# Layer-0 aggregation in half-block rounds of nine tiles, with nine gather slots and columns from register words

### What does this kernel compute?

```python
def _rgcn_conv(x, edge_index, edge_type, basis, comp, root, bias):
    W = jnp.einsum('rb,bde->rde', comp, basis)
    h = jnp.einsum('nd,rde->nre', x, W)
    msg = h[src, edge_type]
    seg = dst * R + edge_type
    sums = jax.ops.segment_sum(msg, seg, num_segments=n * R)
    cnt = jax.ops.segment_sum(jnp.ones((msg.shape[0],), msg.dtype), seg, num_segments=n * R)
    mean = sums / jnp.maximum(cnt, 1.0)[:, None]
    return mean.reshape(n, R, -1).sum(axis=1) + x @ root + bias
...
h = jax.nn.relu(_rgcn_conv(layernorm(x), edge_index, edge_type, basis0, comp0, root0, bias0))
h = jax.nn.relu(_rgcn_conv(h, edge_index, edge_type, basis1, comp1, root1, bias1))
```

### What was edited?

In layer 0 TensorE's loop makes 196 turns of half a block instead of 98 of a block. Each turn takes nine tiles from nine fixed slots; the other nine slots are used by layer 1 alone. Every tile, the first and the last of a block too, takes its columns from a register word, three words a half, of which the third holds one field. Three products with a column of zeros open the PSUM groups before the first half. The last tile's gather, left out where a block has none, has a semaphore of its own, whose count is loaded in every turn; GpSimd raises it once before the loop with one gather into a slot that layer 0 does not use. Layer 1 keeps whole blocks, but reads the new words, five a block where there were four. The diff, cut to its core (the semaphores' starting counts and the callers' arguments are left out):

```diff
 FIELDS, FIELD = 4, 6
-WORDS = (TILES - 2) // FIELDS
+HALF = TILES // 2
+HWORDS = -(-HALF // FIELDS)
+WORDS = 2 * HWORDS
...
-        def summed(eng, G, h, back=0):
-            eng.wait_ge(used[TILES - 1], G * 2 + (START + h + 1 - back))
+        def summed(eng, layer, G, h, back=0):
+            if layer == 1:
+                eng.wait_ge(used[TILES - 1], (G - PAIRS) * 2 + (2 * START + h + 1 - back))
+            elif not isinstance(G, int) or G > 0 or h >= back:
+                eng.wait_ge(freed[HALF - 1], G * 4 + (START + 2 * (h + 1 - back)))
...
                                       in_=a.rearrange("(p c) -> p c", c=CAP),
                                       in_offset=bass.IndirectOffsetOnAxis(ap=start_i[0:BLOCKS, 0:1], axis=1)).then_inc(win_in, 16)
-            def gather(layer, h, k):
-                gp.indirect_dma_start(out=slot[:, k, :], out_offset=None, in_=table[layer],
-                                      in_offset=bass.IndirectOffsetOnAxis(ap=idx[:, h, k:k + 1], axis=0)).then_inc(gathered[k], 16)
-            def gathers(layer, G):
-                blocks = [gp.snap(G * 2 + (START + h)) for h in range(2)]
+            def gather(layer, h, k, place, done):
+                gp.indirect_dma_start(out=slot[:, place, :], out_offset=None, in_=table[layer],
+                                      in_offset=bass.IndirectOffsetOnAxis(ap=idx[:, h, k:k + 1], axis=0)).then_inc(done, 16)
+            def gathers(layer, p):
+                G = p + layer * PAIRS
                 for h in range(2):
-                    n = blocks[h]
                     gp.wait_ge(idx_in[h], G * 48 + 48)
                     for k in range(TILES):
+                        half, j = divmod(k, HALF)
                         if k % RUN == 0:
-                            gp.wait_ge(used[k + RUN - 1], n)
+                            if layer == 0:
+                                gp.wait_ge(freed[j + RUN - 1], p * 4 + (START + 2 * h + half))
+                            else:
+                                gp.wait_ge(used[k + RUN - 1], p * 2 + (2 * START + h))
                             plain()
                         if k < TILES - 1:
-                            gather(layer, h, k)
-                    with gp.If(gp.value_load(last_tile[0:1, bass.ds((G - layer * PAIRS) * 2 + h, 1)], min_val=0,
-                                             max_val=1)):
-                        gather(layer, h, TILES - 1)
+                            if layer == 0:
+                                gather(0, h, k, j, landed[j])
+                            else:
+                                gather(1, h, k, k, gathered[k])
+                    with gp.If(gp.value_load(last_tile[0:1, bass.ds(p * 2 + h, 1)], min_val=0, max_val=1)):
+                        if layer == 0:
+                            gather(0, h, TILES - 1, HALF - 1, landed_last)
+                        else:
+                            gather(1, h, TILES - 1, TILES - 1, gathered[TILES - 1])
             def general_sums(layer):
...
             with gp.Else():
+                gp.wait_ge(idx_in[0], 48)
+                gather(0, 0, 0, HALF, landed_last)
                 with gp.Fori(0, PAIRS) as p:
...
                 gp.wait_ge(parts_out, 16 * PAIRS)
-                with gp.Fori(PAIRS, 2 * PAIRS) as p:
+                for q in freed.values():
+                    gp.wait_ge(q, START + 2 * BLOCKS)
+                with gp.Fori(0, PAIRS) as p:
                     gathers(1, p)
...
                                                in1=base[:, k:k + 1], op0=ALU.add, op1=ALU.min))
-            field = base[:, 1:TILES - 1].rearrange("p (w j) -> p w j", j=FIELDS)
-            ch.link(v.tensor_copy(word, field[:, :, FIELDS - 1]))
+            halves = base.rearrange("p (h j) -> p h j", h=2)
+            words = word.rearrange("p (h w) -> p h w", h=2)
+            field = halves[:, :, 0:HALF - 1].rearrange("p h (w j) -> p h w j", j=FIELDS)
+            v.tensor_copy(words[:, :, HWORDS - 1], halves[:, :, HALF - 1])
+            packed = words[:, :, 0:HWORDS - 1]
+            ch.link(v.tensor_copy(packed, field[:, :, :, FIELDS - 1]))
             for j in range(FIELDS - 2, -1, -1):
-                ch.link(v.scalar_tensor_tensor(out=word, in0=word, scalar=float(1 << FIELD), in1=field[:, :, j],
-                                               op0=ALU.mult, op1=ALU.add))
+                ch.link(v.scalar_tensor_tensor(out=packed, in0=packed, scalar=float(1 << FIELD),
+                                               in1=field[:, :, :, j], op0=ALU.mult, op1=ALU.add))
             v.tensor_copy(word_i, word)
...
             v.tensor_copy(last_tile[:, :], C[0:1, P:P + BLOCKS])
-            ch.link(v.tensor_scalar(last_count[:, 0, :], C[0:1, 2 * P:2 * P + BLOCKS], 16.0, None, ALU.mult))
-            v.tensor_scalar(last_count[:, 1, :], C[0:1, 2 * P:2 * P + BLOCKS],
-                            C[0:1, 2 * P + BLOCKS - 1:2 * P + BLOCKS], 16.0, ALU.add, ALU.mult)
+            counted = C[0:1, 2 * P:2 * P + BLOCKS]
+            v.tensor_scalar(last_count[:, :], counted, 16.0, None, ALU.mult)
+            v.memset(last_half[:, 0:1, 0:1], 16 * START)
+            v.tensor_scalar(last_half[:, 1:BLOCKS, 0], C[0:1, 2 * P:2 * P + BLOCKS - 1], float(START), 16.0, ALU.add,
+                            ALU.mult)
+            ch.link(v.tensor_scalar(last_half[:, :, 1], counted, float(START), 16.0, ALU.add, ALU.mult))
             v.tensor_scalar(general_i[:, :], C[0:1, 0:1], float(E), None, ALU.is_lt).then_inc(general_known, 1)
...
                         last = t.transpose(S[f][:, at], sums_sb[h][:, q, f * P:(f + 1) * P], ident[:, :])
-                last.then_inc(used[TILES - 1], 1)
+                if layer == 0:
+                    last.then_inc(freed[HALF - 1], 2)
+                else:
+                    last.then_inc(used[TILES - 1], 1)
...
+            def word_register(part, w):
+                word = pe.alloc_register(f"word{next(loads)}")
+                pe.reg_load(word, off_words[0:1, part, w:w + 1])
+                return word
+            def columns(word, field):
+                col = bass.RuntimeValue.of_register_unchecked(word, min_val=0, max_val=1 << 27)
+                col = (col >> (FIELD * field)) & (SLOTS - R)
+                return bass.ds(col.with_bounds(min_val=0, max_val=TOP), COLS)
+            off_words = off[:, :, :].rearrange("a h (f w) -> a (h f) w", f=2)
+            hot_halves = hot[:, :, :, :].rearrange("p h (f j) c -> p (h f) j c", f=2)
+            def half_block(m):
+                n = m >> 1
+                pe.wait_ge(sc_ready, n + START)
+                pe.wait_ge(hot_ready, n + 1)
+                with pe.If((m & 1) == 0):
+                    for z in (C, *S):
+                        t.matmul(z[:, 0:1], ones_b[:, :], zero_b[:, :], start=True, stop=False, skip_group_check=True)
+                part = bass.ds(m & 3, 1)
+                full = pe.snap(m * 16 + 16, min_val=16)
+                for j in range(HALF):
+                    if j % FIELDS == 0:
+                        word = word_register(part, j // FIELDS)
+                    at = columns(word, j % FIELDS)
+                    oh = hot_halves[:, part, j, :]
+                    pe.wait_ge(landed[j], full if j < HALF - 1 else n * 16 + 16)
+                    if j == HALF - 1:
+                        pe.wait_ge(landed_last, pe.value_load(last_half[:, :, :].rearrange("a n f -> a (n f)")[
+                            0:1, bass.ds(m, 1)], min_val=16, max_val=32 * BLOCKS))
+                    t.matmul(C[:, at], ones_b[:, :], oh, start=False, stop=(j == HALF - 1), skip_group_check=True)
+                    for f in range(HALVES):
+                        for q in range(PARTS):
+                            last = t.matmul(S[f][:, at], slot[:, j, q * D + f * P:q * D + (f + 1) * P], oh,
+                                            start=False, stop=(j == HALF - 1 and q == PARTS - 1),
+                                            skip_group_check=True)
+                    if j % RUN == RUN - 1:
+                        last.then_inc(freed[j], 1)
             class Block:
...
-                def __init__(self, layer, n, h=None):
-                    b = n - layer * BLOCKS
-                    static = isinstance(n, int)
-                    self.layer, self.k = layer, 0
-                    self.one = bass.ds(b & 1, 1) if h is None else slice(h, h + 1)
-                    self.at = slice(b, b + 1) if static else bass.ds(b, 1)
-                    pe.wait_ge(sc_ready, n + START)
-                    pe.wait_ge(hot_ready, n + 1)
-                    self.full = 16 * n + 16 if static else pe.snap(n * 16 + 16, min_val=16)
+                def __init__(self, p, h):
+                    b = p * 2 + h
+                    self.h, self.k = h, 0
+                    self.at = slice(b, b + 1) if isinstance(b, int) else bass.ds(b, 1)
+                    pe.wait_ge(sc_ready, b + (BLOCKS + START))
```

(88 more changed lines are left out.)

### Where does the old version spend its time?

The page is one execution under the profiler, slowest core; times in us unless marked ns, Lnnn a source line. Parts: engine busy times, 40 slices in busy tenths (PEclk is TensorE's granted clock), DMA queues, the critical chain, the costliest instruction groups (busy, mean ns, idle before and its releaser), DMA issues.

```text
span 5979.8 us, 119596 instructions
## 1 busy us (share of the span) xinstructions
PE 4202.9 (70%) x38119; PEld 3496.9 (58%) x38120; DVE 2997.1 (50%) x6579; ACT 996.0 (17%) x2518; POOL 3282.3 (55%) x3374
## 2 busy tenths in 40 slices
PE   1355555655565555655488888888888888888888
PEld 1244444444444444444377777777777777777777
DVE  5355555555455545555345545445454454545444
ACT  3000000000000000000023223222232222323223
POOL 0566666666666666664555555555555555555551
PEclk9555555555555555555699999999999999999999
DMA  4555444444444444443544444444444444444441
GB/s 147 148 153 151 137 132 129 131 132 130 126 131 132 129 132 130 125 131 99 142 121 123 123 119 119 122 119 123 121 119 122 124 118 125 120 121 123 118 122 42
DMA packets 344658, 749.04 MB, mean 125 GB/s; under 512 B 128323, under 2 KB 167806, under 8 KB 344430
## 3 DMA queue, kind: packets, MB, share of 16 engines
q0 software_dynamic: 215040, 662.09, 39.8%
q1 hardware_dynamic: 115510, 70.49, 4.5%
q10 hardware_dynamic: 14076, 16.04, 0.7%
HBM read 719.00 MB, written 29.35 MB: 125 GB/s over the span
## 4 chain that ended last, share of the span: by engine, by line
PE 48%; issue 27%; another core or an unknown queue 10%; DVE 8%; ACT 5%; DMA 1%; DVEq 0%; SPq 0%; ACTq 0%; POOL 0%; POOLq 0%
PE bank L1228 13%; PE bank L1324 10%; PE bank L1311 10%; PE bank L1260 5%; PE bank L1224 5%; DVE scaled L934 2%; ACT act L689 2%; ACT L689 1%; PE bank L1288 1%; ACT L695 1%; PE bank L1289 1%; PE bank L1256 1%; DVE mixed L902 1%; DVE inv L928 1%
## 5 line engine op out<-in xcount | busy, mean ns | idle before, releaser
L556 POOL DMA_INDIRECT slot<-table,idx x3354 | 3276.5, 977 | 2544.9 <-issue 1045.7
L1228 PE MATMUL bank<-hot,slot 128*128 (+1 forms) x21168 | 1522.5, 215 | 572.1 <-issue 547.9
L1228 PEld LDWEIGHTS bank<-hot,slot 128*128 128x128 bf16 x21168 | 1185.4, 110 | 844.3 <-issue 714.1
L1311 PE MATMUL bank<-xnT,ffn_w 128*128 128x128 f32 x6272 | 909.2, 290 | 67.8 <-DVE hot L918 36.1
L1324 PE MATMUL bank<-ffn_w,act 128*128 128x256 f32 x3136 | 888.3, 413 | 46.1 <-ACT act L689 42.3
L1311 PEld LDWEIGHTS bank<-xnT,ffn_w 128*128 128x128 f32 x6272 | 785.2, 196 | 97.4 <-issue 89.6
L1224 PE MATMUL bank<-hot,ones_b 128*128 x1764 | 401.7, 228 | 625.6 <-issue 460.0
L1224 PEld LDWEIGHTS bank<-hot,ones_b 128*128 128x128 bf16 x1764 | 182.7, 104 | 862.2 <-issue 790.3
L1324 PEld LDWEIGHTS bank<-ffn_w,act 128*128 128x128 f32 x3136 | 570.1, 199 | 130.4 <-ACT act L689 47.7
L927 DVE TENSOR_SCALAR inv<-bank 128x512 f32<-128x512 f32 x98 | 67.8, 692 | 1145.4 <-remote 621.4
L902 DVE SCALAR_TENSOR_TENSOR mixed<-scaled,small,mixed 128x256 f32<-128x256 f32 x1372 | 574.1, 481 | 12.2
(11 more groups left out here) (147 smaller groups left out, 2323.6 us busy)
## 6 DMA issues: line engine op xcount, KB each, us to landing
slot<-table,idx POOLq DMA_INDIRECT x3354
inv<-inv_d SPq DMA_DIRECT2D x98, 256.0 KB
table<-ffn_w SPq DMA_DIRECT2D x7, 1344.0 KB, 6.0
table<-parts ACTq DMA_DIRECT2D x49, 192.0 KB
ffn_w<-in_L_ffn_W_dram SPq DMA_DIRECT2D x16, 512.0 KB
xcur<-in_x_dram SPq DMA_DIRECT2D x48, 128.0 KB
out_dram<-o ACTq DMA_DIRECT2D x48, 128.0 KB
ffn_w<-in_x_dram SPq DMA_DIRECT2D x6, 896.0 KB, 9.5
```

Of the source, the lines that this page charges most:

```text
L556: gp.indirect_dma_start(out=slot[:, k, :], out_offset=None, in_=table[layer], in_offset=bass.IndirectOffsetOnAxis(ap=idx[:, h, k:k + 1], a ...
L1228: last = t.matmul(S[f][:, at], slot[:, k, q * D + f * P:q * D + (f + 1) * P], oh, start=(k == 0 and q == 0), stop=(k == TILES - 1 and q == ...
L1311: last = t.matmul(HP[e % 2][:, c * P:(c + 1) * P], w1_sb[:, e, k, c * P:(c + 1) * P], xnT[:, k, :], start=(k == 0), stop=(k == HALVES - 1))
```

### How long did it take before?

| | before |
|---|---|
| time, median of 3 (lowest to highest) | 5985.69 us (5980.36 to 5999.31) |
| profiled execution: own time, span | 5981.6 us, 5979.8 us |
| granted TensorE clock, whole span | 0.759 |
| PE / DVE / ACT / POOL busy, whole span | 4202.9 / 2997.1 / 996.0 / 3282.3 us |
| layer 0, a stretch of 2590 us (200 to 2790): PE / DVE / POOL busy, PEclk | 1518.66 / 1358.48 / 1634.57 us, 0.56 |
| later, 3110 us (2790 to 5900): PE / DVE / POOL busy, PEclk | 2575.54 / 1505.83 / 1622.22 us, 0.91 |

### Did it help?

Change in run time: +4.7%.

The changed kernel takes 6262.89 us (median of 9 runs, 6246.55 to 6272.02) against 5978.74 us (10 runs, 5963.31 to 5999.31): 1.0472 times as long, 95% interval 1.0453 to 1.0491, or 284 us more.

A forecast was written before the change was run, and what follows sets the result against it. GpSimd was taken to set layer 0's pace, 53.3 us a pair. Layer 0 was put at +0.5 us a pair, about +25 us, and layer 1 at +10 to +20 us, giving 6022 us, range 5900 to 6130.

The forecast's parts named there:

- right in sign: Whole kernel: 6022 us forecast against 5978.74 us before; chances 0.55 for slower, 0.15 for the same, 0.30 for faster.
- the slack: Layer 0: nine gathers, about 11.4 us, against TensorE's 8 to 9 us; GpSimd just keeps free slots, slack about 3 us.
- the shorter run-ahead of GpSimd: Layer 0: GpSimd's run-ahead falls from eighteen tiles to nine, counted against the wait for freed slots that could go.
- this estimated term: Layer 0: TensorE's wait for VectorE's scaling plus its first three tiles, estimated at 8 to 9 us.
- GpSimd sets the pace: Layer 0: gathers 33.7, steps 9.6, remote stops 7.5 and slot waits 2.6 us fill a pair, 53.4 us in all.
- stops on something remote: Layer 0, GpSimd: 7.5 us a pair, listed apart from the 2.6 us of waits for slots TensorE has not freed.
- New work on TensorE: Layer 0: two words, one count, three opening products, one loop turn a block; about 2 us, partly hidden in the second half.
- One more word load a block: Layer 1: at most 98 x 0.43 = 42 us, by half hidden, so about +10 to +20 us.
- The feared other side: Shorter round: TensorE loses most stops, GpSimd never waits for slots, 100 of 126 us go, about 5890 us; faster 0.30.
- stops inside a tile: Layer 0, TensorE: stops up to 1.18 us without any wait; in the faster case most of its stops go.

### Why was the prediction right in sign and far too small?

**The main cause: with nine slots GpSimd can gather the second half of a block only while TensorE reads the first, and the circle (gather, landing, products, scaling, products of the next block, freed slots) has no slack.** Nine slots, given to the kernel before and nothing else, cost 85 us; in the changed kernel's form with a whole-block turn they cost 149 us (209 us over the kernel before with nine, 60 us with eighteen); and with nine slots and half-block turns kept, freeing each slot by itself instead of three at a time took 187 of the 284 us back. In the trace GpSimd's waits for the counts by which TensorE frees slots rose from 10.0 to 16.7 us a pair of blocks, which is the whole lengthening of a pair from 53.3 to 60.0 us.

**The step that failed: the slack.** The prediction was 6022 us, in a range of 5900 to 6130, and the kernel took 6262.89. It rightly named the shorter run-ahead of GpSimd as a cost, but set nine gathers (11.4 us) against TensorE's wait for VectorE's scaling and its first three tiles, which it estimated at 8 to 9 us, got 3 us of slack for GpSimd, and made it +25 us in layer 0, where the profiled executions differ by 298.7 us. In one block of the changed kernel this estimated term was 14.11 us: 4.19 us from TensorE's last tile until VectorE starts, 6.01 us of scaling, 1.29 us to the next first tile and 2.62 us until GpSimd may go on. That is more than nine gathers take, so there was no slack. (On average between 1000 and 2200 us the first three of these steps took 10.1 us in place of 11.49, which gives 12.7 us and no slack either.) The rest of the circle was not in the sum at all: 11.53 us for eight gathers and a stop, 2.49 us until the last has landed and 2.51 us to TensorE's last tile, 30.64 us with the term above. The Trainium skill, "Perfetto Trace Analysis", section "DMA Instruction — SWDGE (GPSIMD)", says that the profiled interval of a DMA issued by GpSimd ends with its descriptors and not with its data. The trace agrees: 2.49 us lie between the end of a gather and the product that waited for it.

**"GpSimd sets the pace" did not hold for the kernel before.** The prediction filled the 53.3 us of a pair with GpSimd's gathers, steps and stops, and took only 2.6 us of them for waits on TensorE. The 7.5 us that it called stops on something remote were such waits too, each ended by a rise of one of TensorE's counts: GpSimd waited 10.0 us a pair and needed 43.3 for itself. TensorE, for its part, had no wait over 0.15 us between 300 and 2700 us that a landing gather ended. TensorE and VectorE filled the pair by turns: a block was 18.9 us on TensorE, 1.4 us until VectorE began, 6.0 us of scaling and 0.5 us to the next tile, 26.8 us in all. Eighteen slots kept the gathers ahead of that; with nine, TensorE waits 5.5 us a pair for landings.

**New work on TensorE "partly hidden": mis-sized.** The prediction put two more register words (of packed columns), one more loaded count of landings, three opening products and one more loop turn at about 2 us a block, partly hidden where TensorE waits for gathers anyway; the kernel before had no such waits. Register words, opening products and counts cost 60 us where eighteen slots and a whole-block turn remain. There TensorE's first tile came 1.5 us after the scaling instead of 0.5, and the block that follows was shorter (17.6 us on TensorE); with nine slots in the same form the first tile came after 2.0 us and the block was not shorter (19.6 us). The parts alone, 85 us for nine slots and 60 us for the new work, make 145 us; together they cost 209. The longer step lying on the circle would explain this, but no run shows it by itself.

**The half-block turn itself** cost 75 us with nine slots (284 us more with it, 209 us with a whole turn). In the timelines between 1000 and 2200 us most of that is VectorE starting later (2.0 against 1.5 us a block after TensorE's last tile). VectorE is not slow to start: in the second block of a pair it began 0.02 us after TensorE's count of the last tile rose. It is the count that rises late, 4.17 us after the recorded end of the product that raises it in the block followed above; what holds it stays open. That it matters was seen when the last tile's count of gathers was loaded early: TensorE's blocks were 0.6 us shorter, VectorE started 0.4 us later, and 12 us came back, which is not clear of the noise.

**Layer 1: near, but not shown.** One more word load a block was put at 10 to 20 us, and from the last reciprocal of layer 0 to the end the profile of the changed kernel is 19.9 us longer. In four further profiles that keep the same layer 1 this difference was -13.1, 2.2, 16.6 and 20.7 us, so that the one figure says little.

**The feared other side did half happen.** The prediction's way to a faster kernel was that TensorE loses most of its stops inside a tile. It did: idle time before the products with gathered rows went from 408.6 us in 45 pairs to 11.3 us in 40. It brought nothing, since TensorE then waits for landing gathers and VectorE instead.

### What carries over to other kernels?

When a ring of buffers is cut, follow the circle once around (refill issued, landed, consumed, drained, freed) and add every step of it, landing and late starts included; a comparison of two of its steps finds slack that isn't there. Before an engine is said to set the pace, find out which count ended each of its stops, those with no named releaser too. If the ring must be small, free it one buffer at a time: here that was worth 187 us. And price new work on a short ring by the circle, not by what it cost on a long one.

### What was not expected of the hardware?

- A stationary operand addressed through a register, where the moving one and the columns already were, took a tile of seven products from 0.59 to 1.17 us, and the kernel to 6896.09 us.
- TensorE's stops inside a tile, for which the trace shows no wait for data, shrank with nine slots and with the new form of the loop: idle time before the products with gathered rows was 9.1 us a pair before, 3.5 in the new form with a whole-block turn and eighteen slots (153.6 us in 44 pairs), 2.5 with nine slots in the loop of before (108.0 us in 43.5 pairs), 0.7 with both (27.9 us in 41.5 pairs), 0.3 in the changed kernel. The Trainium skill, "Runtime: NRT & Kernel Launch", section "Instruction fetch mechanics", says that a taken branch whose target isn't in the window already fetched stalls the engine until the fetch is done. If these stops are such stalls, the runs here don't bear out branches as the main thing: the changed kernel has twice the loop turns and the fewest stops. That fetching catches up while TensorE waits would fit, but wasn't tested.
- TensorE's count of a tile can rise microseconds after the recorded end of the product that raises it. VectorE began the scaling of a pair's second block a mean 3.84 us after TensorE's last tile, 1.19 us in the kernel before, and 0.02 us after the rise of the count in both. In three such places VectorE started 0.78, 0.78 and 0.77 us ahead of GpSimd's next gather after a stop (1541.32 and 1542.10, 1601.15 and 1601.93, and with the count loaded early 1531.54 and 1532.31). Both waited for the same count, which rose at 1541.30, 1601.13 and 1531.51, 4.17, 4.16 and 4.84 us after the product's recorded end. In the first of these places the two counts raised by `turn`, whose products are recorded to end at 1538.25 and 1539.96, rose with it, at 1541.34 and 1541.44. What held them back stays open.
